# Two adaLN transformer layers on one core: layer norms on Pool, evictions of layer 1 on DVE, the first maxima placed among the layer norms

### What is the reference?

```python
for layer in (0, 1):
    sa, ca, ga, sb, cb, gb = mod(layer)            # per batch: shift, scale, gate, twice
    h = layernorm(x) * (1 + ca) + sa
    x = x + ga * attention(h)                      # 16 heads of 8 features, 512 x 512 scores each
    h = layernorm(x) * (1 + cb) + sb
    x = x + gb * experts(h)
# layer 0: softmax attention, values scaled by a small network on the means of q and k;
#          8 experts of 256 hidden, best 2 taken
# layer 1: s(logits - max) / sum, s(x) = 1 / (1 - x (1 - x/2 (1 - x/3))) for x < 0;
#          32 experts of 128 hidden, best 4 taken, and a shared one of 512 hidden
# an expert: down(silu(gate(h)) * up(h)); all are computed, and weighted by the router
```

### What was edited?

- `norm0`, `norm1` and `h_lo` (the two passes of a layer norm and its modulation, and the low half of h) run on Pool and not on DVE. The two passes of `norm1` and `h_lo` come once in each of the 16 batches, `norm0` once in each of the 8 batches of layer 1.
- In layer 1 `o_copy` and `a_copy`, evictions of PSUM, run on DVE and not on ACT (40 of 128 x 512).
- `p_sum` (the sums of h over the tokens, eight of 128 x 512) runs on ACT and not on DVE.
- The steps k and q of group 0 and the maxima of groups 0 and 1 get planned times of their own. The maxima of group 0 lie among the layer norms of the opening. Those of group 1 take the banks B_S and B_T pairs in turn, and a matmul pair of this group waits for the maximum before the last one.
- Some fractions of the plan move: `set3` in both layers, `gate_step` in layer 0, `w_tr` in the first batch of layer 1. `late` is 0 everywhere.

```diff
-PLAN = [{"k": -0.62, "q": -0.474, "set0": 0.24, "set1": 0.332, "set2": 0.424, "set3": 0.516, "set4": 0.601,
+PLAN = [{"k": -0.62, "q": -0.474, "set0": 0.24, "set1": 0.332, "set2": 0.424, "set3": 0.498, "set4": 0.601,
...
-         "route5": 1.29, "w_tr": 1.4, "gate": 0.01, "gate_step": 0.032, "up": 0.6, "up_step": 0.182,
+         "route5": 1.29, "w_tr": 1.4, "gate": 0.01, "gate_step": 0.039, "up": 0.6, "up_step": 0.182,
...
+        {"k": -0.607, "q": -0.5, "set0": -0.4, "set1": -0.285, "set2": -0.17, "set3": -0.033, "set4": 0.075,
...
-         "route": 0.66, "route5": 0.896, "w_tr": 1.042, "mean0": -3.675, "var0": -3.356, "gate": 0.01,
...
+         "route": 0.66, "route5": 0.896, "w_tr": 0.981}]
...
+FIRST, FIRST_STEP = (-56.0, -32.0), (3.0, 1.3)
+
+def plan(p):
+    return PLAN[5] if p == NB else PLAN[layer(p)]
+
 def strips_at(g, u):
+    if g < LEAD and u < PAIRS:
+        return FIRST[g] + FIRST_STEP[g] * u
     w, d = window(g - LEAD)
...
-        a = ws + ds * z["k"]
+        a = ws + ds * z["k"] if g else -59.6
...
-        a = ws + ds * z["q"]
+        a = ws + ds * z["q"] if g else -58.8
...
+        def score_bank(n):
+            return B_T if n // PAIRS == 1 and n % 2 else B_S
...
+                elif kind == "norm0":                                  # on Pool, as it was on DVE
...
+                    nc.gpsimd.tensor_tensor(xc0[:, :], xc0[:, :], sq0[:, :], ALU.mult).then_inc(S["norm0"], 1)
...
+                elif kind == "norm1":
...
+                    pool.wait_ge(S["rstd1"], n + 1)
+                    pool.wait_ge(S["cent1"], n + 1)
+                    nc.gpsimd.tensor_tensor(xc1[:, :], xc1[:, :], sq1[:, :], ALU.mult).then_inc(S["norm1"], 1)
+                    pool.wait_ge(S["norm1"], n + 1)
+                    nc.gpsimd.tensor_scalar(h1[:, :], xc1[:, :], modb[:, b, o0 + 1:o0 + 2], modb[:, b, o0:o0 + 1], ALU.mult,
+                                     ALU.add).then_inc(S["hr1"], 1)
+                elif kind == "h_lo":
...
+                    nc.gpsimd.tensor_tensor(hlo[:, n % 2, :], h1[:, :], hhi[:, n % 2, :].bitcast(F32), ALU.subtract)\
+                        .then_inc(S["hlor"], 1)
...
-                        wait(pe, "s_red", n)
+                        wait(pe, "s_red", n - 1 if g == 1 and u > 0 else n)
+                        if n == PAIRS + 1:
+                            wait(pe, "p_log", NB)
...
-                            last = mm(ps[:, B_S + k, :], qst[r, g % STACKS, q * P:(q + 1) * P], kst[r, g % STACKS, :],
+                            last = mm(ps[:, score_bank(n) + k, :], qst[r, g % STACKS, q * P:(q + 1) * P], kst[r, g % STACKS, :],
...
+                elif kind == "p_sum":
+                    act.wait_ge(S["p_h"], n + 1)
+                    wait(act, "p_sum", n)
+                    nc.scalar.activation(sq0[:, :], h0[:, n, :], ACT.Copy, accum_out=hsum[:, n:n + 1]).then_inc(S["p_sum"], 1)
...
-                    ve.tensor_reduce(hsum[:, n:n + 1], h0[:, n, :], AX.X, ALU.add).then_inc(S["p_sum"], 1)
...
+                elif kind == "o_copy" and n >= HALF:                   # on DVE; below HALF on ACT as before
+                    dve.wait_ge(S["pv"], QUADS * (n + 1))
+                    dve.wait_ge(S["o_tr"], n)
+                    ve.tensor_copy(o[:, :], ps[:, B_PV, :]).then_inc(S["o_c"], 1)
+                elif kind == "a_copy" and n >= NB:
+                    dve.wait_ge(S["a_tr"], n + 1)
+                    dve.wait_ge(S["proj"], n)
+                    ve.tensor_copy(ao[:, :], shared("a_tr", n)).then_inc(S["a_ev"], 1)
```

More of the change, by code:

```diff
@@ L133, in window @@
     return LEN0 * HALF + GAP + LEN1 * (GROUPS + 1 - HALF) + 8.0 + LENT * (w - GROUPS - 1), LENT
-PLAN = [{"k": -0.62, "q": -0.474, "set0": 0.24, "set1": 0.332, "set2": 0.424, "set3": 0.516, "set4": 0.601,
+PLAN = [{"k": -0.62, "q": -0.474, "set0": 0.24, "set1": 0.332, "set2": 0.424, "set3": 0.498, "set4": 0.601,
          "set5": 0.7, "set6": 0.792, "set7": 0.887, "shift": 0.84, "pv": 3.421, "out": 1.112, "out_tr": 0.647,
          "v": 0.057, "a_tr": 0.2, "proj": 0.3, "mean": 0.433, "var": 0.586, "route": 0.754, "route_exp2": 1.21,
-         "route5": 1.29, "w_tr": 1.4, "gate": 0.01, "gate_step": 0.032, "up": 0.6, "up_step": 0.182,
-         "weigh": 3.0, "down": 2.8},
+         "route5": 1.29, "w_tr": 1.4, "gate": 0.01, "gate_step": 0.039, "up": 0.6, "up_step": 0.182,
+         "weigh": 3.0, "down": 2.8, "late": 0.0},
+        {"k": -0.607, "q": -0.5, "set0": -0.4, "set1": -0.285, "set2": -0.17, "set3": -0.033, "set4": 0.075,
+         "set5": 0.185, "set6": 0.3, "set7": 0.415, "shift": 2.7, "ln": 0.493, "ln_step": 0.128, "pv": 4.8,
+         "out": 0.963, "out_tr": 0.9, "v": 0.204, "a_tr": 0.103, "proj": 0.124, "mean": 0.317, "var": 0.5,
+         "route": 0.66, "route5": 0.896, "w_tr": 1.042, "mean0": -3.675, "var0": -3.356, "gate": 0.01,
+         "gate_step": 0.038, "up": 0.356, "up_step": 0.064, "weigh": 1.24, "down": 4.373, "late": 0.0},
+        {"score": 0.008, "score_step": 0.134},
+        {"gate": 0.252, "gate_step": 0.044, "up": 0.649, "up_step": 0.128, "weigh": 2.271, "down": 2.969,
+         "late": 0.0},
+        {"gate": 0.049, "gate_step": 0.111, "up": 0.208, "up_step": 0.112, "weigh": 4.915, "down": 2.809,
+         "late": 0.0},
         {"k": -0.607, "q": -0.5, "set0": -0.4, "set1": -0.285, "set2": -0.17, "set3": -0.045, "set4": 0.075,
@@ L171, in strips_at @@
         return w + d * (PLAN[2]["score"] + PLAN[2]["score_step"] * u)
-    return w + d * PLAN[(g - LEAD) // HALF]["set%d" % u] if u < PAIRS else strips_at(g, u - 1) + 1.8
+    return w + d * plan((g - LEAD) // NG)["set%d" % u] if u < PAIRS else strips_at(g, u - 1) + 1.8
 def program():
@@ L214, in program @@
         w, d = window(g)
-        z = PLAN[l]
+        z = plan(p)
         ws, ds = window(g - LEAD)
-        a = ws + ds * z["k"]
+        a = ws + ds * z["k"] if g else -59.6
         put(a, "k_mm", g)
@@ L321, in program @@
             z = PLAN[l] if p < NB - 1 or NB <= p < PHASES - 1 else PLAN[3 if p < NB else 4]
-            gate, up = w + d * (z["gate"] + z["gate_step"] * i), w + d * (z["up"] + z["up_step"] * i)
+            gate, up = w + d * (z["gate"] + z["gate_step"] * i), w + d * (z["up"] + z["up_step"] * i + (z["late"] if k == 0 else 0))
             put(gate, "gate", n)
@@ L634, in emit @@
                     nc.gpsimd.tensor_tensor(v, v.bitcast(F32), shr[:, :].bitcast(F32), ALU.add).then_inc(S["sh_q"], 1)
+                elif kind == "norm0":
+                    i = n - NB
+                    o0 = M_PER + M_SA
+                    pool.wait_ge(S["rstd0"], i + 1)
+                    pool.wait_ge(S["cent0"], i + 1)
+                    nc.gpsimd.tensor_tensor(xc0[:, :], xc0[:, :], sq0[:, :], ALU.mult).then_inc(S["norm0"], 1)
+                    pool.wait_ge(S["norm0"], i + 1)
+                    if i >= 1:
+                        pool.wait_ge(S["q_mm"], NG * n)
+                        pool.wait_ge(S["v_mm"], n)
+                    nc.gpsimd.tensor_scalar(h[:, :], xc0[:, :], modb[:, i, o0 + 1:o0 + 2], modb[:, i, o0:o0 + 1], ALU.mult,
+                                     ALU.add).then_inc(S["hr0"], 1)
+                elif kind == "norm1":
+                    l, b = divmod(n, NB)
+                    o0 = l * M_PER + M_SB
+                    pool.wait_ge(S["rstd1"], n + 1)
[5 more added lines that the diff above has]
+                elif kind == "h_lo":
+                    pool.wait_ge(S["hr1"], n + 1)
+                    pool.wait_ge(S["hhir"], n + 1)
+                    wait(pool, "u_mm", chunk0(n - 1) if n >= 2 else 0)
+                    nc.gpsimd.tensor_tensor(hlo[:, n % 2, :], h1[:, :], hhi[:, n % 2, :].bitcast(F32), ALU.subtract)\
+                        .then_inc(S["hlor"], 1)
                 elif kind == "weigh":
@@ L965, in emit @@
                         .then_inc(S["ln_p"], 1)
+                elif kind == "o_copy" and n < HALF:
+                    act.wait_ge(S["pv"], QUADS * (n + 1))
+                    wait(act, "o_tr", n)
+                    nc.scalar.activation(o[:, :], ps[:, B_PV, :], ACT.Copy).then_inc(S["o_c"], 1)
+                elif kind == "a_copy" and n < NB:
+                    act.wait_ge(S["a_tr"], n + 1)
+                    wait(act, "proj", n)
+                    if n == 0:
+                        act.wait_ge(S["ka_d"], KA_ALL)
+                    nc.scalar.activation(ao[:, :], shared("a_tr", n), ACT.Copy, scale=modb[:, n, M_VAL:M_VAL + 1])\
+                        .then_inc(S["a_ev"], 1)
                 elif kind == "recip":
@@ L971, in emit @@
                     nc.scalar.activation(v, v, ACT.Exp, scale=-1.0).then_inc(S["ex_p"], 1)
[L972 to L985, removed]
                 elif kind == "sq0":
@@ L1096, in emit @@
                                      modb[:, n, M_SA:M_SA + 1], ALU.mult, ALU.add).then_inc(S["p_h"], 1)
-                elif kind == "p_sum":
-                    dve.wait_ge(S["p_h"], n + 1)
```

(3 more changed lines are left out.)

### Where does the old version spend its time?

How to read it: one execution, slowest core, us unless ns; L and a number is a source line. 1 busy time by engine, 2 the same in 40 slices (tenths; PEclk the granted TensorE clock), 3 DMA queues, 4 the chain that set the end, 5 groups by cost and what they waited for, 6 DMA issues and landing times.

```text
span 2256.8 us, 27630 instructions
## 1 busy us (share of the span) xinstructions
PE 1977.4 (88%) x8784; PEld 915.4 (41%) x8784; DVE 1562.1 (69%) x2384; ACT 1646.5 (73%) x1742; POOL 619.3 (27%) x508
## 2 busy tenths in 40 slices
PE   6778989888898987777899899898998998998999
PEld 2223334333343332323344444444444444444456
DVE  5666676676766665766777878778778778786443
ACT  3356666666666664787898989898898989889932
POOL 1202222313233321121133232231241332323235
PEclk8578999999999998888999999999999999999999
DMA  4221333424243332021254444443452543534656
GB/s 126 74 73 61 89 119 95 124 85 122 90 118 111 104 95 61 19 72 55 60 179 125 127 143 129 137 153 103 140 178 78 171 136 113 162 119 142 190 161 205
DMA packets 153485, 262.03 MB, mean 116 GB/s; under 512 B 14912, under 2 KB 48576, under 8 KB 153344
## 3 DMA queue, kind: packets, MB, share of 16 engines
q1 hardware_dynamic: 152048, 259.07, 37.6%
q10 hardware_dynamic: 1296, 1.20, 0.2%
HBM read 241.73 MB, written 21.89 MB: 117 GB/s over the span
## 4 chain that ended last, share of the span: by engine, by line
PE 59%; DVE 20%; ACT 10%; issue 8%; DMA 2%; POOL 0%; DVEq 0%; ACTq 0%; SPq 0%; POOLq 0%
PE ps L866 14%; PE ps L856 8%; DVE mx L1168 7%; PE ps L764 6%; PE ps L793 6%; PE ps L858 6%; PE ps L857 6%; PE ps L734 4%; DVE sil L1271 4%; ACT pr L958 2%; ACT sil L1029 2%; DVE pr L1197 2%; PE ps L777 1%; ACT pr L964 1%; DVE kst L1149 1%
## 5 line engine op out<-in xcount | busy, mean ns | idle before, releaser
L1168 DVE TENSOR_REDUCE mx<-ps 128x2 f32<-128x1024 f32 x512 | 625.4, 1222 | 210.7 <-PE ps L764 207.2
L641 POOL TENSOR_TENSOR sil<-sil,wbr 128x512 f32<-128x512 f32 x384 | 487.8, 1291 | 649.5 <-ACT sil L1029 379.4
L856 PE MATMUL ps<-hhi,wl 128*128 128x512 f32 x832 | 486.7, 585 | 50.5 <-DVE kst L1149 19.3
L866 PE MATMUL ps<-sil,wl 128*128 128x512 f32 x832 | 456.2, 630 | 21.3 <-DVE sil L1271 17.5
L1271 DVE TENSOR_TENSOR sil<-sil,ps 128x512 f32<-128x512 f32 x416 | 284.7, 684 | 179.5 <-PE ps L858 173.8
L956 ACT ACTIVATE pr<-ps 128x1024 f32<-128x1024 f32 x256 | 261.7, 1022 | 194.2 <-PE ps L770 191.4
L764 PE MATMUL ps<-kst,qst 32*128 32x512 f32 x1024 | 268.8, 519 | 128.8 <-DVE mx L1168 59.6
L1029 ACT ACTIVATE sil<-ps 128x512 f32<-128x512 f32 x416 | 248.3, 599 | 157.4 <-PE ps L858 151.3
L857 PE MATMUL ps<-hlo,wl 128*128 128x512 f32 x832 | 331.8, 399 | 0.0
L858 PE MATMUL ps<-hhi,wl 128*128 128x512 f32 x832 | 331.2, 398 | 0.0
L1197 DVE SCALAR_TENSOR_TENSOR pr<-pr,ps 128x1024 f32<-128x1024 f32 x256 | 310.4, 1212 | 25.9 <-ACT pr L958 25.4
(11 more groups left out here) (161 smaller groups left out, 1633.2 us busy)
## 6 DMA issues: line engine op xcount, KB each, us to landing
wl<-wsc SPq DMA_DIRECT2D x416, 320.0 KB, 3.0
wbr<-w_rows SPq DMA_DIRECT2D x320, 256.0 KB, 3.8
wsc<-sil SPq DMA_DIRECT2D x52, 256.0 KB, 3.5
sil<-in_ffg SPq DMA_DIRECT2D x13, 256.0 KB, 3.2
wsc<-in_ffd SPq DMA_DIRECT2D x13, 256.0 KB, 3.9
sil<-in_ffu SPq DMA_DIRECT2D x13, 256.0 KB, 3.7
pr<-in_xT SPq DMA_DIRECT2D x8, 256.0 KB, 2.7
xa<-in_xT SPq DMA_DIRECT2D x8, 256.0 KB, 3.3
```

Of the source, the lines that this page charges most:

```text
L641: nc.gpsimd.tensor_tensor(v, v, wbr[:, e % WBR, :], ALU.mult).then_inc(S["t_r"], 1)
L856: mm(m, w[0], hhi[:, p % 2, :], start=True, stop=False)
L866: mm(ps[:, B_ACC, :], wl[:, n % RING, 4, :].bitcast(F32), sil[:, sil_slot(n), :], start=(c == 0), stop=(c == CHUNKS[layer(p)] - 1)).then_i ...
L1168: ve.tensor_reduce(mx[:, n // PAIRS % 2, q, j:j + 2], ps[:, B_S:B_S + 2, :], AX.X, ALU.max).then_inc(S["s_red"], 1)
```

### How fast was the old version?

| | |
|---|---|
| time, median of 3 runs (lowest, highest) | 2255.89 us (2251.68, 2264.19) |
| the profiled execution: its time, its span | 2258.59 us, 2256.8 us |
| PE busy | 1977.4 us (88%) |
| PE weight loads | 915.4 us (41%) |
| DVE busy | 1562.1 us (69%) |
| ACT busy | 1646.5 us (73%) |
| POOL busy | 619.3 us (27%) |
| chain that ended last | PE 59%, DVE 20%, ACT 10%, issue 8%, DMA 2% |

### Did it help?

The kernel now needs 0.60% less time.

The changed kernel took 2244.82 us (median of 7 runs, 2238.69 to 2248.58) against 2255.89 us before: 11 us less, a ratio of 0.9940 with a 95% interval from 0.9921 to 0.9958. The ratio stands for 13.5 us, and the two medians alone give 0.9951; both lie within the interval. The forecast was 2237 us, in a range from 2217 to 2257.

What follows compares the result with a forecast made beforehand. TensorE was taken to set the pace, busy 1977.4 of 2256.8 us, its idle time being what can be won. 2255.9 - 12 (opening) - 8 (layer 1), layer 0 cancelling, made 2236 us; predicted 2237 us, range 2217 to 2257.

Steps and rivals of the forecast that it cites:

- 12 us for the opening: Opening, 47 to 80 us: maxima moved among the norms and two pairs of banks save 12 us in all.
- 8 us for the evictions: Layer 1: a third of ACT's relief of 24 us and a little at the routing come back, 8 us.
- 8 us from maxima among the norms: Opening: about five more maxima move among the norms, saving 10 us, less 2 us by which the norms get later.
- eight times 0.8 us from two pairs of PSUM banks: Opening: the eight maxima of the second group save some 0.8 us each with two pairs of banks.
- k and q of that group take some of this: Opening: k and q of the second group take part of the saving; no separate size given.
- a third of the 24 us of evictions: Layer 1: ACT loses five evictions of 0.6 us per batch, 24 us in all; a third is expected back.
- DVE's relief: Layer 0: DVE loses 2 us per batch, which cancels against the added wait.
- 1 us of added wait per batch: Layer 0, chain variance, norm, router matmul: slower Pool passes (1.28 us against 0.74) add about 1 us per batch.
- the other side: Router matmuls and gates wait 3 us in each of 16 batches, 48 us lost, about 2284 us; slower 0.09.
- the queue behind runs of weighing: Pool: norms queue behind runs of weighing up to 5 us long, the source of the feared 48 us.

### Why was the prediction right on the time and wrong on three of its parts?

**The main cause.** The change made the kernel 11 us faster by the medians (2255.89 to 2244.82 us) and 13.5 us by the ratio (0.9940), and two parts brought most of it. Six reordered places in TensorE's program at the crossing from layer 0 to layer 1, put on the kernel before by themselves, gave a ratio of 0.9975 (0.9958 to 0.9992), 5.6 us. The new opening (the score maxima of the first two groups, taken on DVE, placed among the first layer norms and on two pairs of PSUM banks, with the sums of h on ACT) by itself gave 0.9979 (0.9961 to 0.9997), 4.7 us. The norms on Pool alone measured 0.9984 (0.9963 to 1.0005), 3.6 us that are not clear of zero, or 2.9 us that are when all kernels are brought to the same time at half clock, and the evictions of layer 1 on DVE alone 1.0005 (0.9985 to 1.0025), no gain. The prediction said 2237 us, within 8 us of the result, and that was luck in part: it counted 12 us for the opening and 8 us for the evictions, which brought 4.7 us and nothing, and the reordered places, which it left out, made up for some of that.

**The opening: right mechanism, wrong size.** The forecast was 12 us: 8 us from maxima among the norms and eight times 0.8 us from two pairs of PSUM banks, less something. Both work as described: norms and maxima share DVE, and the first maximum of the second group starts 6.1 us earlier (54.4 us against 60.5). Its eight maxima run back to back in 9.14 us, and the last of them starts 14.8 us earlier (62.3 us against 77.1), so another 8.7 us came within this group, from the second pair of banks and from other steps having left its gaps. The missed step is what lies behind them. The shift of the first group, and the keys and queries of the third, had been done in the gaps that the shared bank left between the maxima. With the gaps closed they became a serial chain, and the next maximum comes 8.8 us after the last one where it had come 2.3 us after: 6.5 of the 14.8 us are given back. Placing these steps between the maxima again brought the distance back to 2.3 us and was worth 2.5 us over the opening alone, at equal time at half clock. Of the lead that is left at that maximum (9.6 us with the opening alone) about half reaches the time, and where the rest goes stays open. The forecast had named this work ("k and q of that group take some of this") and didn't price it as a chain.

**The first batch and the clock.** In the profiled execution of the changed kernel another 6 us of the lead are gone by the end of the first batch, and there the clock shows. Two pairs of projection matmuls, before (start, duration, engine, line):

```profile
111.50 1.12 PE L734 MATMUL ps<-pr,aw 128*128 128x512 f32 x2
...
113.30 1.12 PE L734 MATMUL ps<-pr,aw 128*128 128x512 f32 x2
```

and after:

```profile
103.97 2.08 PE L781 MATMUL ps<-pr,aw 128*128 128x512 f32 x2
...
107.23 2.08 PE L781 MATMUL ps<-pr,aw 128*128 128x512 f32 x2
```

They took 2.08 us each at a granted clock of 0.50 (1.2 GHz) and 1.12 us at 1.00 (2.4 GHz). From the first maximum of the third group to that of the seventh the changed kernel had 59 us at half clock, and the one before 43 us. This differs between executions of the same order of work: with everything but the reordered places it was 41 us, though its order is that of the changed kernel up to the crossing of the layers, after 800 us, and with the reordered places alone it was 53 us, though its order is that of the kernel before up to there. The stretch took 93.2 us in the changed kernel and 86.8 us with everything but the reordered places. So these 6 us are that execution's own and no effect of the change.

**Layer 1: the 8 us from ACT's relief didn't come.** The forecast took ACT, busy for 494 of 610 us about the crossing and in layer 1, for the fullest engine after TensorE, and expected back a third of the 24 us of evictions that move to DVE, and a little more. With the evictions alone on DVE the kernel was no faster than before, and the distance between equal steps in two neighbouring windows of one group each stayed at 37.8 us. The wrong step is the reading of a busy share as a limit. In one window before, an eviction of the head outputs ran on ACT from 1339.21 to 1339.80 us while DVE was idle, for 2.36 us until a matmul released it at 1341.29. So the step moved from one engine off the path to another one, where it takes 0.69 us and not 0.59.

**Layer 0: nothing lost, for another reason.** The forecast set DVE's relief against 1 us of added wait per batch for the slower Pool passes, and named a loss of 48 us as the other side. No wait was added: from the variance matmul to the router matmuls it is 5.35 us before and 5.33 us after in the same batch. On DVE the norm stood 1.2 us in the queue behind a maximum and a product, on Pool it started 0.08 us after its input. Over all 16 batches the same wait was 1.1 us in the mean on DVE, and at most 0.11 us on Pool with the norms alone moved, so the queue behind runs of weighing, which the forecast feared, never formed. Latency is queue plus duration; the forecast looked for a queue on Pool and overlooked the one on DVE. For 512 elements in the best case of a tight loop the Trainium skill (GPSIMD Engine Reference, section 3.1) gives 769 ns measured. The trace agrees for the one-input pass of 512 elements per partition, with 773 ns.

**The fractions of the plan: not priced, and a good third of the outcome.** The change also moves a few of the planned times by which the steps are sorted. The forecast didn't mention them, and so put them at nothing. They reorder only six places on TensorE, all about the crossing of the layers, and three steps on ACT and DVE with them. In one of them a query matmul had waited 1.07 us for its bank with a pair of score matmuls stuck behind it that needed nothing of the sort. In the stretches between maxima the four largest effects, 1.4, 0.6, 1.0 and 1.2 to 2.5 us (the clock has a share in the last), add up to 4.2 to 5.5 us. That the other five places work by such a wait too was not looked at one by one.

### What carries over to other kernels?

Where every engine runs a fixed order, first list which neighbours a change turns round: six turned places on TensorE, one of them shown to be a wait in front of work that was ready, were worth 5.6 us, and the 40 evictions moved to DVE nothing. Before closing the gaps of a serial stretch, list what had been done in them, and place it anew. And before taking work off a busy engine, see whether equal marks in two neighbouring windows move when it goes; a step may well go to a slower engine when that one is idle at that moment, as what counts is the queue in front of it plus its duration.

### What did the hardware show that was not expected?

The scatter between runs of one kernel goes for the most part with TensorE's clock: the correlation of time and time at half clock is 0.92 over 119 runs, and each us at half clock goes with 0.25 us of time. The Trainium skill (TensorE: Matmul & The Clock Gate, Terms) puts the penalty at the throttled time times (1 - K/N), which at half clock is 0.5 us per us. Here it is half of that, and the measurement decides. That TensorE at half clock partly fills time in which it would have waited for DVE or ACT is a reading that no run tested. For comparisons below half a per cent the clock of each run belongs beside its time: at equal clock the opening with its later steps placed between the maxima leads the opening alone by 2.5 us, by the medians by 8.9 us.
